# Group-normalised per-channel convolution and 2-D spectral mixing on eight cores: preparation by channel quarters in a ring of five buffers, and the convolution's input loaded as four shifted copies

### What does this kernel compute?

```python
# x: (16, 512, 64, 64) float32
def _L0_conv_ref(x, K_w, K_b, conv0_w, conv0_b, ln_w, ln_b, conv1_w, conv1_b):
    query = x.reshape(b, c, hw)
    key = jnp.einsum('bchw,oc->bohw', x, K_w) + K_b[None, :, None, None]      # 49 logits per pixel
    key = jax.nn.softmax(key.reshape(b, kk, hw).transpose(0, 2, 1), axis=1)   # over the pixels
    filters = jnp.einsum('bcn,bnk->bck', query, key).reshape(b, c, k, k)      # 7x7 taps per channel
    filters = jnp.einsum('bcij,oc->boij', filters, conv0_w) + conv0_b[None, :, None, None]
    filters = relu(layernorm over (c, i, j) of filters * ln_w + ln_b)
    filters = jnp.einsum('bcij,oc->boij', filters, conv1_w) + conv1_b[None, :, None, None]
    return depthwise 7x7 convolution of x with filters, padding 3
def _L1_conv_ref(x, weights1, weights2):
    x_ft = jnp.fft.fft2(x)
    out1 = jnp.einsum('bixy,ioxy->boxy', x_ft[:, :m1, :m2, :], w1)
    out2 = jnp.einsum('bixy,ioxy->boxy', x_ft[:, -m1:, :m2, :], w2)
    return real(ifft2(concatenate([out1, zeros, out2], axis=1)))
# _gn: group norm, 32 groups of 16 channels over all pixels
x = x + _L0_conv_ref(_gn(x), ...)
x = x + _L1_conv_ref(_gn(x), weights1, weights2)
```

### Which lines change?

The 2 MB blocks of an image now hold a quarter of the channels with all their pixels, and go round a ring of five. Statistics, mean, variance, scale and logits run once per quarter, so that they can follow each block's arrival; the turn of a quarter follows its logits. The transposed exponentials of all pixels are written back into `z`, and the taps are gathered quarter by quarter with 128 columns a product instead of 512; each gathered quarter frees its block. The tables of slots are new: an image takes 38 slots from start to ready instead of 26 (31 for the last), at the same distance of 16, and 18 convolution steps lie in the preparation, 18 in the forward transform and 28 in the mixing. For the first 36 of the 64 steps (`WIDE`) one DMA loads the input as four copies, each an element further, on all 128 partitions; the later 28 are copied by ScalarE and VectorE as before. The rim is now corrected after the copies, on 128 partitions, with a wider mask (`EDGE` from 20 to 38). The blocks of weights and images are loaded with `max_dma_last_dim=4096`.

```diff
--- before.py
+++ after.py
 GSTEPS = BLOCK_STEPS
 GPAIRS = GSTEPS * PAIRQ
 BR = 3
+PIECE = 4096
 XR, WR, ST = 4, 4, 3
-RIM_OPS = 3
-EDGE = 2 * KBLK + 2
+RIM_OPS = 2
+SIDES = 4
+EDGE = SIDES * KBLK + 2
+XRUN = PAIRQ * ERUN - COPIES + 1
 TK = 64
 HALF = HW // 2
...
-PERIOD, SPAN = 16, 26
+PERIOD, SPAN, LAST_SOONER = 16, 38, 7
 START = [PERIOD * _b for _b in range(IMGS)]
 READY = [_s + SPAN for _s in START]
-CONV_AT = (1, 11, 12, 13, 14, 15)
-LAST_CONV_AT = (16, 18, 20, 21, 23, 24, 25)
-SHIFT_FROM = START[-1] + 11
+READY[-1] -= LAST_SOONER
+RIMMED = [_s + PERIOD + 1 for _s in START]
+CONV_AT = (7, 11, 13, 14)
+LAST_CONV_AT = (17, 23, 24, 25, 26, 27, 28, 29, 30, 31)
...
-PE_AT = {0: ["mean"], 1: ["var"], 2: ["logits0"], 3: ["logits1"], 4: ["logits2"], 5: ["logits3", "rims", "logit_bias"],
-         7: ["peer_max", "eturn0", "eturn1"], 8: ["gather0", "eturn2"], 9: ["gather1", "eturn3"], 10: ["gather2"],
-         11: ["gather3", "total"], 12: ["taps"], 13: ["conv0"], 17: ["ln_mean"], 19: ["ln_var"], 22: ["conv1"],
-         25: ["bias_fold"]}
-DVE_AT = {0: ["stats2", "sum_means", "group_mean"], 1: ["group_var"], 2: ["means_by_tile"], 3: ["early_stats"],
-          5: ["logit_bias", "rims"], 6: ["logit_max"], 7: ["turn0", "peer_max"], 8: ["turn1"], 9: ["turn2"],
-          10: ["turn3", "weigh"], 11: ["total", "next_stats0"], 13: ["next_stats1"], 15: ["fil_stats"],
-          18: ["ln_mean"], 19: ["ln_var"], 20: ["ln_relu"], 26: ["bias_out"]}
-ACT_AT = {1: ["root"], 6: ["exp"], 7: ["eturn0", "eturn1"], 8: ["eturn2", "peer_exp", "image0"], 9: ["eturn3", "image1"],
-          10: ["image2"], 11: ["normalise", "early_image"], 12: ["taps"], 14: ["conv0"], 19: ["ln_root"], 22: ["conv1"]}
-POOL_AT = {23: ["band_fill"]}
-SP_AT = {2: ["spectral0", "spectral1"], 24: ["band_out"], 25: ["bands_in"], 26: ["spectral2"]}
+PE_AT = {2: ["mean0"], 4: ["var0"], 7: ["mean1"], 8: ["var1", "logits0"], 9: ["mean2"], 10: ["logits1"], 11: ["var2"],
+         12: ["mean3", "logits2"], 13: ["var3"], 15: ["logits3", "logit_bias", "rims"], 17: ["peer_max"],
+         18: ["eturn0", "eturn1", "eturn2", "eturn3", "total"], 19: ["gather0"], 20: ["gather1"], 21: ["gather2"],
+         22: ["gather3"], 23: ["taps"], 24: ["conv0"], 26: ["ln_mean"], 28: ["ln_var"], 32: ["conv1"], 39: ["bias_fold"]}
+DVE_AT = {0: ["stats0"], 1: ["sum_means0"], 3: ["group_mean0"], 4: ["group_var0"], 5: ["scale0", "stats1", "sum_means1"],
+          6: ["half2"], 7: ["group_mean1", "rest2", "sum_means2"], 8: ["group_var1", "scale1"], 9: ["half3", "group_mean2"],
+          10: ["rest3", "sum_means3"], 11: ["group_var2", "scale2", "half_turn0"], 12: ["group_mean3", "rest_turn0"],
+          13: ["group_var3", "tile_means"], 14: ["scale3"], 15: ["turn1", "tile_scales"], 16: ["logit_max", "rims"],
+          17: ["peer_max", "weigh"], 18: ["turn2"], 19: ["total"], 20: ["turn3"],
+          25: ["fil_stats"], 27: ["ln_mean"], 29: ["ln_var"], 31: ["ln_relu"], 39: ["bias_out"]}
+ACT_AT = {5: ["root0"], 8: ["root1"], 11: ["root2"], 13: ["root3"], 16: ["exp"], 17: ["peer_exp"],
+          18: ["eturn0", "eturn1", "eturn2", "eturn3"], 20: ["image0"], 21: ["image1"], 22: ["image2"],
+          23: ["image3", "normalise", "taps"], 24: ["conv0"], 30: ["ln_root"], 35: ["conv1"]}
+POOL_AT = {36: ["band_fill"]}
+SP_AT = {37: ["band_out"], 38: ["bands_in"]}
+LAST_AT = {26: 25, 27: 26, 28: 26, 29: 27, 30: 27, 31: 27, 32: 28, 35: 28, 36: 29, 37: 30, 38: 31, 39: 32}
+IMAGE_AT = {START[-1] + 11: 0, START[-1] + 20: 1, START[-1] + 30: 2}
 UNITS = HW // P
 QTR = P // 4
 CG = C // QTR
 TURNS = 16
-XSLOTS = NCH + 1
-CHUNK = TURNS // NCH
+XSLOTS = T + 1
+QCG = CG // T
+CHUNK = TURNS // T
...
-PLACES = [("var", 0), ("rows", 0, 4), ("rows", 0, 11), ("columns", 0, 1), ("columns", 0, 6), ("pair", 1), ("pair", 1), ("mean", 1),
-          ("var", 1), ("rows", 1, 7), ("columns", 1, 2), ("columns", 1, 7), ("after", 1)]
+PLACES = [("pair", 0), ("pair", 0), ("pair", 0), ("mean", 0), ("var", 0), ("rows", 0, 4), ("rows", 0, 11),
+          ("columns", 0, 1), ("columns", 0, 6), ("pair", 1), ("pair", 1), ("pair", 1), ("mean", 1), ("var", 1), ("rows", 1, 7),
+          ("columns", 1, 2), ("columns", 1, 7), ("after", 1)]
 FORWARD_STEPS = len(PLACES)
+WIDE = EARLY + FORWARD_STEPS
...
+        self.next["copy"] = self.next["shift"] = WIDE
...
     def load(self, sp, n):
         if n >= XR:
             sp.wait_ge(self.step_done, n - XR + 1)
-        src = self.x_steps[ORDER[n]].rearrange("p (q w) -> p q w", q=PAIRQ)
-        sp.dma_start(self.xs[0:QP, n % XR], src).then_inc(self.xs_in[n % XR], 16)
+        src = self.x_steps[ORDER[n]]
+        if n < WIDE:
+            src = bass.AP(src.tensor, src.offset, [[1, COPIES], [PAIRQ * ERUN, QP], [1, XRUN]])
+            dst = self.xs[:, n % XR].rearrange("p q w -> p (q w)")[:, 0:XRUN]
+        else:
+            dst = self.xs[0:QP, n % XR].rearrange("p q w -> p (q w)")
+        sp.dma_start(dst, src).then_inc(self.xs_in[n % XR], 16)
...
         pool.wait_ge(self.rims_set, img + 1)
         if n:
             pool.wait_ge(self.rimmed, RIM_OPS * n)
-        pairs = self.rim[0:QP, img, pair:pair + PAIRQ].unsqueeze(2)
+        pairs = self.rim[:, img, pair:pair + PAIRQ].unsqueeze(2)
         self.nc.gpsimd.tensor_tensor(
-            self.edge[0:QP], pairs.broadcast_to([QP, PAIRQ, EDGE]),
-            self.edge_mask[0:QP].unsqueeze(1).broadcast_to([QP, PAIRQ, EDGE]), ALU.mult).then_inc(self.edged, 1)
+            self.edge_rows[:], pairs.broadcast_to([P, PAIRQ, 2]),
+            self.edge_mask[:, SIDES * KBLK:].unsqueeze(1).broadcast_to([P, PAIRQ, 2]), ALU.mult).then_inc(self.edged, 1)
+        self.nc.gpsimd.tensor_tensor(
+            self.edge_sides[:].rearrange("p (q s) -> p q s", q=PAIRQ), pairs.broadcast_to([P, PAIRQ, SIDES * KBLK]),
+            self.edge_mask[:, 0:SIDES * KBLK].unsqueeze(1).broadcast_to([P, PAIRQ, SIDES * KBLK]), ALU.mult).then_inc(self.edged, 1)
         pool.wait_ge(self.xs_in[n % XR], 16 * (n // XR + 1))
-        cells = self.xs[0:QP, n % XR].rearrange("p q (k w) -> p q k w", w=WB)
-        self.nc.gpsimd.tensor_copy(cells[:, :, :, ::WB - 1], pairs.unsqueeze(3).broadcast_to([QP, PAIRQ, KBLK, 2])
-                                   ).then_inc(self.rimmed, 1)
-        pool.wait_ge(self.edged, n + 1)
-        rows = cells[:, :, ::KBLK - 1, 2:WO + 1]
+        if n >= WIDE:
+            pool.wait_ge(self.shifted, n - WIDE + 1)
+        pool.wait_ge(self.edged, 2 * n + 1)
+        rows = self.xs[:, n % XR].rearrange("p q (k w) -> p q k w", w=WB)[:, :, ::KBLK - 1, 2:WO - 2]
         self.nc.gpsimd.tensor_tensor(
-            rows, rows, self.edge[0:QP, :, 2 * KBLK:].unsqueeze(3).broadcast_to([QP, PAIRQ, 2, WO - 1]), ALU.add
-        ).then_inc(self.rimmed, 1)
-        sides = cells[:, :, :, 1:WO + 2:WO]
+            rows, rows, self.edge_rows[:].unsqueeze(3).broadcast_to([P, PAIRQ, 2, WO - 4]), ALU.add).then_inc(self.rimmed, 1)
+        pool.wait_ge(self.edged, 2 * n + 2)
+        sides = self.xs[:, n % XR].rearrange("p q (k w) -> p (q k) w", w=WB)[:, :, 0:WO].rearrange("p m (a b) -> p m a b", b=2)
+        sides = sides[:, :, ::WO // 2 - 1]
         self.nc.gpsimd.tensor_tensor(
-            sides, sides, self.edge[0:QP, :, 0:2 * KBLK].rearrange("p q (k s) -> p q k s", s=2), ALU.add
-        ).then_inc(self.rimmed, 1)
+            sides, sides, self.edge_sides[:].rearrange("p (m a b) -> p m a b", a=2, b=2), ALU.add).then_inc(self.rimmed, 1)
...
-        act.wait_ge(self.rimmed, RIM_OPS * (n + 1))
+        act.wait_ge(self.xs_in[n % XR], 16 * (n // XR + 1))
         self.nc.scalar.copy(self.xs[QP:2 * QP, n % XR, :, 0:ERUN - 1], self.xs[0:QP, n % XR, :, 1:ERUN]
                             ).then_inc(self.copied, 1)
...
-        dve.wait_ge(self.copied, n + 1)
-        self.nc.vector.tensor_copy(self.xs[2 * QP:4 * QP, n % XR, :, 0:ERUN - 2], self.xs[0:2 * QP, n % XR, :, 2:ERUN]
+        dve.wait_ge(self.copied, n - WIDE + 1)
+        self.nc.vector.tensor_copy(self.xs[2 * QP:4 * QP, n % XR, :, 0:ERUN - 3], self.xs[0:2 * QP, n % XR, :, 2:ERUN - 1]
                                    ).then_inc(self.shifted, 1)
 
-    def shift_by_act(self, act, n):
-
-        act.wait_ge(self.copied, n + 1)
-        self.nc.scalar.copy(self.xs[2 * QP:4 * QP, n % XR, :, 0:ERUN - 2], self.xs[0:2 * QP, n % XR, :, 2:ERUN]
-                            ).then_inc(self.shifted, 1)
...
-            pe.wait_ge(self.shifted, n + 1)
+            pe.wait_ge(self.rimmed, RIM_OPS * (n + 1))
             pe.wait_ge(self.expanded, 2 * (n + 1))
...
-        self.weights = [shared[:, slot] for slot in (1, 2, 4, 0, 3)]
-        self.img = [shared[:, slot].rearrange("p (c w) -> p c w", w=W) for slot in (0, 3)]
+        self.weights = [shared[:, slot] for slot in (3, 4, 0, 1, 2)]
+        self.img = [shared[:, slot].rearrange("p (c w) -> p c w", w=W) for slot in (1, 2)]
         self.w_in = [sem(f"w_in{i}") for i in range(WRING)]
         self.img_in = [sem("img_in0"), sem("img_in1")]
```

(267 more changed lines are left out.)

185 lines of the change are left out of this document (82 added, 103 removed).

### What does the profiler show before the change?

How to read it: one execution, slowest core, us unless ns; L and a number is a source line. 1 busy time by engine, 2 the same in 40 slices (tenths; PEclk the granted TensorE clock), 3 DMA queues, 4 the chain that set the end, 5 groups by cost and what they waited for, 6 DMA issues and landing times. The chain is left out here.

```text
span 910.7 us, 21076 instructions; the slowest of 8 cores (887.9 to 910.7 us)
## 1 busy us (share of the span) xinstructions
PE 602.2 (66%) x9250; PEld 373.3 (41%) x9250; DVE 394.4 (43%) x756; ACT 329.5 (36%) x425; POOL 257.1 (28%) x430
## 2 busy tenths in 40 slices
PE   0188499459985996774284683567755677567645
PEld 0043454234643372452163462434433444345535
DVE  3748858434853271461421613233322324342217
ACT  0101104684246124763275472134433433334100
POOL 4000002640222023773543634133153314440000
PEclk9998588668675766665598695777877878979778
DMA  9844606941393528634649557999999989988658
GB/s 282 267 112 154 217 1 139 297 132 28 62 297 94 97 43 243 204 116 94 111 141 233 140 174 219 297 262 306 303 298 304 285 270 319 317 276 300 263 121 278
DMA packets 86484, 184.37 MB, mean 202 GB/s; under 512 B 48568, under 2 KB 66744, under 8 KB 77048
## 3 DMA queue, kind: packets, MB, share of 16 engines
q1 hardware_dynamic: 77032, 83.32, 34.6%
q10 hardware_dynamic: 9360, 99.70, 33.6%
HBM read 152.32 MB, written 30.68 MB: 201 GB/s over the span
## 5 line engine op out<-in xcount | busy, mean ns | idle before, releaser
L328 PE MATMUL conv_ps<-xs,ws 128*32 128x256 f32 x2048 | 174.7, 496 | 43.5 <-DMA ident<-in_ident 12.6
L285 ACT COPY xs<-xs 32x2512 f32<-32x2512 f32 x64 | 146.4, 2287 | 71.7 <-POOL xs L261 62.8
L304 DVE COPY xs<-xs 64x2504 f32<-64x2504 f32 x50 | 80.3, 1608 | 208.8 <-ACT xs L285 208.7
L328 PEld LDWEIGHTS conv_ps<-xs,ws 128*32 128x32 f32 x2048 | 75.3, 137 | 130.2 <-issue 74.7
L1460 PE MATMUL m_ps<-xt,xr 128*32 128x64 f32 x4224 | 80.2, 235 | 46.6 <-issue 44.3
L276 POOL TENSOR_TENSOR ws<-bands,ch_mask 128x256 f32<-128x256 f32 x128 | 86.9, 695 | 71.0 <-DMA bands<-band 71.0
L1460 PEld LDWEIGHTS m_ps<-xt,xr 128*32 128x32 f32 x4224 | 72.8, 120 | 59.3 <-issue 57.0
L706 DVE BATCH_NORM_STATS2 stats<-xt 128x6 f32<-128x256 f32 x256 | 84.8, 410 | 24.2 <-DMA xt<-in_x_pix 24.2
L253 POOL COPY xs<-rim 32x144 f32<-32x144 f32 x64 | 26.1, 408 | 239.6 <-DMA xs<-in_x_steps 239.4
L794 DVE STREAM_TRANSPOSE xt<-xt 128x1024 f32<-128x1024 f32 x64 | 73.0, 1206 | 0.0
L923 PE MATMUL z_ps<-xt,kws 32*64 32x512 f32 x1024 | 67.2, 679 | 4.3 <-DVE kws L748 4.3
(11 more groups left out here) (132 smaller groups left out, 675.2 us busy)
## 6 DMA issues: line engine op xcount, KB each, us to landing
xt<-in_wts ACTq DMA_DIRECT2D x31, 2048.0 KB, 12.3
xt<-in_x_pix ACTq DMA_DIRECT2D x11, 2048.0 KB, 14.2
xs<-in_x_steps SPq DMA_DIRECT2D x64, 315.0 KB, 6.2
y_rest<-stage SPq DMA_DIRECT2D x48, 256.0 KB, 5.7
xt<-in_x_pix SPq DMA_DIRECT2D x5, 2048.0 KB, 18.2
bands<-band SPq DMA_DIRECT2D x16, 512.0 KB, 14.0
spec<-xh SPq DMA_DIRECT2D x2, 2112.0 KB, 11.1
y_blk<-stage SPq DMA_DIRECT2D x16, 256.0 KB, 3.3
```

The lines of the kernel that those rows point to most:

```text
L285: self.nc.scalar.copy(self.xs[QP:2 * QP, n % XR, :, 0:ERUN - 1], self.xs[0:QP, n % XR, :, 1:ERUN]).then_inc(self.copied, 1)
L304: self.nc.vector.tensor_copy(self.xs[2 * QP:4 * QP, n % XR, :, 0:ERUN - 2], self.xs[0:2 * QP, n % XR, :, 2:ERUN]).then_inc(self.shifted, 1)
L328: ins = self.nc.tensor.matmul(self.ps[n % 2][QP * q:QP * (q + 1), part], lhs, rhs, start=s == 0, stop=s == 1)
```

### What were the times without the change?

| what | value |
|---|---|
| median of 3 runs | 898.85 us (896.49 to 908.49) |
| the profiled execution | 912.6 us, span of the slowest core 910.7 us |
| spans of the 8 cores | 887.9 to 910.7 us |
| busy: PE, PEld, DVE, ACT, POOL | 602.2, 373.3, 394.4, 329.5, 257.1 us |
| moved by DMA | 184.37 MB, mean 202 GB/s |
| granted TensorE clock of the cores | 0.769 to 0.814 |

### What was predicted before the run?

In the preparation no engine is full; a chain limits it, 88 us an image. 899 - 55 (15 us for three periods, 10 at the first image) + 22 (forward transform 20, mixing 2) = 866 us, 8 in 10 between 832 and 902.

### Faster or slower?

New time over old: 1.379, so slower.

| | before | after |
|---|---|---|
| median of 4 runs | 903.05 us (896.49 to 908.49) | 1245.42 us (1240.95 to 1246.88) |
| ratio | | 1.379, 95% interval 1.367 to 1.391 |
| span of the slowest core in the profile | 910.7 us | 1242.2 us |
| moved by DMA, mean rate | 184.37 MB, 202 GB/s | 219.26 MB, 177 GB/s |

The account below looks back on a forecast made before the run.

Parts of the forecast that it names:

- 15 us less an image: Preparation, three image periods: overlap by quarters saves about 27 us each, small chains and x loads cost some 12, net 15.
- 10 us less at the first image: Start of the preparation, up to the first gather: the work by quarters saves 10 us at the first image.
- the tail stays: From the last gather to the forward transform, 352 to 443 us: little changes, nothing charged.
- 20 us for the forward transform: Forward transform: 20 us more for five more steps and near 15 MB more loaded, partly in some 40 us free DMA time.
- 2 us in the mixing: Mixing: same weights and narrow loads at DMA share 0.92, one step more, costing 2 us.
- a way to a slower end: Small chains fill VectorE's queue, period stays 88 us, tail and forward transform stretch 30 us: 928 us; over 2% slower 0.13.

### Why was the prediction wrong?

**The main cause.** The prediction priced the wide loads of the convolution by their bytes, at the rate of another load, and charged 20 us in the forward transform, for them and five more steps, and nothing in the tail. That is the step that made the forecast wrong. The new input load of the convolution is one DMA of 1.29 MB whose outermost size is 4, the four copies. It is served at the rate of about four of the sixteen DMA engines: one lands every 12.7 us (101 GB/s) in a window whose DMA share is 0.28. The first 36 steps need one each, and GpSimd waited 522.8 us for them in all. With nothing changed but that load issued as four DMAs, one for each copy with 32 partitions outermost, the time fell from 1245.42 to 988.43 us; in ratios to the kernel before from 1.379 to 1.089, some 260 of about 340 us lost. With the load issued as two DMAs of outermost size 2 it rose to 1640.01 us, one landing every 24.8 us at a share of 0.15. With the outermost size left at 4 and all four copies read from the same unshifted addresses it stayed at 1251.24 us. So these 260 us are due neither to the shift of 4 to 12 bytes, nor to the bytes moved, nor to the number of DMAs.

The Trainium skill states this, in "DMA: Bandwidth & Descriptors", section "Rules for kernel authors": an outermost dimension smaller than 16 confines the whole DMA to at most that many engines. The runs agree: outermost sizes of 2 and 4 gave 24.8 and 12.7 us a load. The same page, section "Specifications", gives about 27 GiB/s for an engine, which is 29 GB/s; the 101 GB/s measured here, shared over four engines, are 25 GB/s each, somewhat less.

**What limits the preparation.** The prediction took a chain, image after image at 88 us, for the limit and not an engine. That fits the kernel before, where TensorE, its busiest engine, worked 231 of the 280 us between the first and the last gather. But it did not follow that quarters shorten the chain.

**The step "15 us less an image".** It failed. The prediction took off 27 us an image for the overlap by quarters and gave back 12 for four small mean-and-variance chains. With the preparation by quarters kept and all loads narrow, an image took 85 us, 3 us less. In the third image's trace the logits, nearly one run of 16.5 us before, became 17.6 us of work spread over 30.9 us, and the gather began 44.5 us after the first logits instead of 31.1. Of the 13 us or so between the quarters, 8.3 were products of conv steps that the tables put there and 3.3 a wait for VectorE; the small products themselves were under 2. And the lead of the first quarter was lost in TensorE's order: its deviations were ready at 188.3 us, but the variance product came at 204.4, behind a conv step that waited 10.7 us for its weights and a product of the dense layers. So the term that was missing is the other work in the order of TensorE, more than the small chains. This is read from one image on one core; no run changed that order. With each wide load as four DMAs an image took 87 us, with the wide loads of outermost size 4 it took 103.

**The step "10 us less at the first image".** It failed in sign: the first gather came 17.8 us later. VectorE's wait for the constants had moved ahead of the first statistics, which began at 35 us instead of 10.8. With two quarters of statistics put back ahead of it, on the kernel with narrow loads, 6.4 us came back; the rest of the 17.8 us was not isolated.

**The step "the tail stays".** It failed: 205 us instead of 91. The prediction charged nothing for wide loads there, but the nine conv steps of the tail wait for them as well. With narrow loads the tail was 106 us, with four DMAs for each wide load 116 us.

**The step "20 us for the forward transform".** It failed, in mechanism and in size. The prediction divided the extra bytes by 281 GB/s, the rate at which the mixing moves its weight blocks, which have 128 partitions outermost. That rate does not hold for a load of outermost size 4: the stage took 274.5 us instead of 121.7, with the DMA at a share of 0.45, so it was not short of DMA as a whole. The mechanism that was forecast, more bytes than the free time of the DMA can take, is seen only with the loads on all engines, and there too 20 us was too little: the stage took 158.4 us, against 128 with narrow loads. Over the whole kernel wide loads as four DMAs, with 34.8 MB more (187.11 against 152.32 MB read), took 988.43 us against 945.20 with narrow loads, some 43 us more. By stages of the profiles that is 10 us in the tail and 30 us in the forward transform, which then ran at a DMA share of 0.93. Reading from unshifted addresses took nothing off these two stages. That the bytes are the reason is likely from this, but not shown: those two kernels also differ in the copies that ScalarE and VectorE make.

**The step "2 us in the mixing".** It held, as far as two profiles tell: the mixing took 300.6 us against 302.0.

**Putting it together.** In ratios to the kernel before: with all loads narrow the rest of the change cost 4.6%, wide loads on all engines 4.3 points more, and the outermost size of 4 another 29 points. Without that last term the kernel, at 988 us, would still be slower, and outside the forecast range of 832 to 902 us. The prediction also named a way to a slower end, 928 us: a period that stays at 88 us, and a tail and forward transform 30 us longer for the wide loads. Its period is nearly right, 87 us with each wide load as four DMAs, but the two stages were then 62 us longer than before, and with the load as it was written 266 us. That 928 lies near the 945 us of the kernel with narrow loads is chance, as that kernel has no wide loads.

### What carries over to other kernels?

Before costing a new DMA, read the outermost size of its access pattern, and take its rate only from transfers of the same shape: here one pattern `[[1, 4], ...]` cost 260 us, and four DMAs with the partitions outermost gave them back. In these profiles the sign was an engine that waits for a load issued long before, while the DMA share stays near 4/16 (0.28), or near 2/16 (0.15) with outermost size 2. Cutting a chain into quarters gained 3 us of the 15 hoped for an image, as the quarters' pieces waited behind other work in TensorE's order: when you plan such a cut, add up the stretch from first logits to gather with all that stands between, not the amount of work.
